# A state-space stage behind a gather of expert rows: rows mixed by VectorE instead of TensorE, and one logarithm a row of softplus

## The chip, the cores and the metric

The kernel runs on one core of a Trainium2 chip. The metric is the device time of one execution in microseconds; of several executions the median counts. All data is float32.

## What is computed

The reference is a two-layer network on x of shape (4, 512, 512): four batch rows of 512 tokens with 512 channels. The part that matters here is the end of layer 0 (a mixture of 16 experts, 4 for each token) and the start of layer 1's state-space block:

```python
# layer 0: the 4 chosen experts of each token, weighted and added to x
y0 = jnp.zeros_like(xf)
y, _ = lax.scan(step, y0, (Wg, Wu, Wd, coeff.T))      # y + expert(xf) * weight
x = x + (y + z).reshape(shape)
# layer 1: r is a gated recurrence of x's side input, times sigmoid(x)
u = conv1d(r, conv_w) + conv_b                        # 4 taps, per channel
x_dbl = einsum('bld,ed->ble', u, xproj_w)             # dt (128), Bm (16), Cm (16)
delta = softplus(einsum('blr,dr->bld', dt, dtproj_w) + dtproj_b)
deltaA = exp(delta[..., None] * -exp(A_log))          # 16 states a channel
h = deltaA * h + delta * Bm * u                       # scan over tokens
y = einsum('bdn,bn->bd', h, Cm) + u * D_skip
x = x + y
```

## The kernel before

Channels lie on the 128 partitions: x is kept in SBUF as 16 blocks of 128 channels by 512 tokens, four blocks (c = 0 to 3) for each batch row b. The change touches one function, state_space (L1325 to L1701), in which each engine has its own program and the engines meet at semaphores.

**Gather and mixing.** The experts' results lie in DRAM, sorted by expert. There are 16 tiles t of 128 tokens, four for each batch row (tt = t % 4). For each tile GpSimd issues four gathers (L1413), one for each chosen expert k, into the buffers of tile position tt; it fills a position again when TensorE has done with it (d_done, L1411). VectorE makes four diagonal matrices of the tile's weights (L1689). TensorE's combine(t) (L1428) multiplies the gathered rows with these diagonals: for each c four matmuls over k add up in PSUM, which weights, sums and transposes at once. When the four tiles of a row are there, VectorE adds the row to x (add, L1612), ScalarE takes the sigmoid of x (L1532), and VectorE multiplies the gate into R (gated, L1618).

**Preparation of a row.** Four convolutions by matmuls with diagonals of the taps (convolve, L1441) give u (L1539). project_dt (L1453) gives dtT. For each c, delta_of (L1459) multiplies dtT by the weights into the one PSUM bank ps_w, and softplus (L1545) is abs, relu, exp(-abs) and log(1 + .) on ScalarE, with VectorE's addition at the end (delta_of, L1624). project_bc (L1466) gives the 32 rows of Bm and Cm. Row 0 is prepared ahead of the scan loop: in the program of TensorE its convolutions stand behind tiles 9 to 12, project_dt behind tile 13, and the four products of delta_of behind all tiles. Row b+1 is prepared within row b's loop.

**Scan loop.** For each row, VectorE first computes du = delta * u (L1647). Then come 16 iterations n, one for each state (m = 16 b + n). TensorE spreads Bm's row n over all partitions (spread, L1472, always two iterations ahead), VectorE multiplies it by du (injection, L1641) and scans (L1637), ScalarE computes the decays (L1573), GpSimd multiplies the states by Cm's row (L1422), and TensorE adds the product into ps_y (L1496). At n = 0 TensorE first puts the four skip products u * D_skip there (L1492), which has to wait until VectorE has taken the row before out of ps_y: take (L1630), in its program behind n = 1 of the next row. The work on row b+1 is written out by hand behind certain n: on TensorE n = 1 to 4 convolve, 5 project_dt, 6 to 9 delta_of, 12 project_bc; on ScalarE n = 3 to 6 convolved, 7 low_rank, 8 to 11 softplus, 15 input_output; on VectorE n = 8 to 11 the additions.

## Time and profile before

| | |
|---|---|
| median of 3 runs | 2718.12 us (2712.49 to 2723.4) |
| the profiled execution | 2715.91 us, span 2714.4 us |
| granted TensorE clock, mean | 0.922 |
| PE busy | 2162.9 us (80%) |
| DVE busy | 1845.7 us (68%) |
| ACT busy | 973.8 us (36%) |
| POOL busy | 536.0 us (20%) |

PE is TensorE, DVE VectorE, ACT ScalarE, POOL GpSimd. The stage that is changed runs from about 1668 us of the span to about 2366; in it the shares are other than over the whole span. A matmul of float32 shows as two records, so x8 are four matmuls. Idle time stands in square brackets behind an instruction, with the work that ended it. Where ScalarE needs another table of functions, the load is a row of its own (ACT_TABLE_LOAD).

### The profile page before, as it was taken

What the parts mean: (1) busy time and instruction counts of PE and PEld (TensorE: products, weight loads), DVE (VectorE), ACT (ScalarE), POOL (GpSimd) and SP (SyncE); (2) the same over time, 40 slices, a digit from 0 to 9 for tenths busy, and PEclk for the clock granted to TensorE, in tenths of its full rate; (3) what the DMA queues carried; (4) which work ended last, traced back from release to release, by engine and by line L of the source; (5) the groups of instructions that cost most, each with busy time, mean ns of one, the idle gap of its engine ahead of it and who ended that gap; (6) DMA issues with size and microseconds to landing.
All of it is one profiled execution on the core that took longest, in us unless ns stands there. A gap on an engine that the chain in (4) does not pass through costs nothing. (4 is left out here: it accounts for less than half of the span.)

```text
span 2714.4 us, 27237 instructions
## 1 busy us (share of the span) xinstructions
PE 2162.9 (80%) x8342; PEld 1125.0 (41%) x8343; DVE 1845.7 (68%) x2475; ACT 973.8 (36%) x1787; POOL 536.0 (20%) x322
## 2 busy tenths in 40 slices
PE   0579999958999788799899997848697967588882
PEld 0245555433634354455455554713232322233331
DVE  8799999941421387688588612249989899638766
ACT  1366666641200133243244321155444443223320
POOL 0100000001126101100100003615555555400000
PEclk9989999988999899899899998969898988789896
DMA  2513223112014434423522214601100110120001
GB/s 89 188 42 125 72 85 110 32 49 87 0 67 181 155 124 168 164 93 117 189 93 93 85 66 173 178 23 32 32 30 30 31 32 31 34 95 11 21 16 31
DMA packets 115021, 221.93 MB, mean 82 GB/s; under 512 B 11760, under 2 KB 28656, under 8 KB 114928
## 3 DMA queue, kind: packets, MB, share of 16 engines
q1 hardware_dynamic: 95216, 152.58, 16.7%
q0 software_dynamic: 19712, 68.17, 7.2%
q8 instruction: 51, 0.84, 0.1%
q14 instruction: 42, 0.34, 0.0%
HBM read 140.89 MB, written 79.82 MB: 81 GB/s over the span
## 5 line engine op out<-in xcount | busy, mean ns | idle before, releaser
L1422 POOL TENSOR_TENSOR v_hC<-v_h,v_c 128x2048 f32<-128x2048 f32 x64 | 295.2, 4612 | 307.7 <-DVE v_h L1637 285.6
L1637 DVE TENSOR_TENSOR_SCAN v_h<-v_dA,bank 128x512 f32<-128x512 f32 x256 | 311.2, 1216 | 30.5 <-ACT v_dA L1573 16.7
L1496 PE MATMUL bank<-v_hC,ident 128*128 128x512 f32 x512 | 262.2, 661 | 4.0 <-POOL v_hC L1422 4.0
L1221 PE MATMUL bank<-wd,hT 128*128 (+1 forms) x480 | 232.9, 623 | 1.1 <-DVE hT L1295 1.1
L1200 PE MATMUL bank<-wg,xgT 128*128 x640 | 209.7, 471 | 16.2 <-DMA wd<-in_WdT 15.6
L1573 ACT ACTIVATE v_dA<-v_delta,v_A 128x512 f32<-128x512 f32 x256 | 163.1, 710 | 158.0 <-DVE v_h L1637 157.9
L1206 PE MATMUL bank<-wu,xgT 128*128 x640 | 202.6, 459 | 0.0
L1641 DVE TENSOR_TENSOR bank<-v_dut,bank 128x512 f32<-128x512 f32 x256 | 171.8, 694 | 21.9 <-PE bank L1478 13.4
L1478 PE MATMUL bank<-v_bcT,ident 128*128 128x512 f32 x128 | 82.8, 734 | 115.8 <-DVE bank L1641 115.1
L1496 PEld LDWEIGHTS bank<-v_hC,ident 128*128 128x128 f32 x512 | 110.9, 217 | 154.8 <-issue 149.5
L1200 PEld LDWEIGHTS bank<-wg,xgT 128*128 128x128 f32 x640 | 122.8, 194 | 115.1 <-issue 65.7
L1257 ACT ACTIVATE xgT<-bank 128x512 f32<-128x512 f32 x80 | 47.8, 597 | 303.7 <-PE bank L1193 303.7
L655 ACT ACTIVATE prob<-bank,nmax 128x128 f32<-128x128 f32 (+3 forms) x256 | 131.5, 530 | 43.8 <-DVE nmax L731 43.7
L1206 PEld LDWEIGHTS bank<-wu,xgT 128*128 128x128 f32 x640 | 115.4, 190 | 51.0
L491 PE MATMUL bank<-at_r,at_wq 128*128 128x512 f32 x128 | 62.8, 636 | 79.1 <-DMA at_wq<-in_Wq 79.1
L1221 PEld LDWEIGHTS bank<-wd,hT 128*128 128x128 f32 (+1 forms) x480 | 90.3, 202 | 85.3 <-issue 85.0
L169 POOL TENSOR_TENSOR wka_p<-wka_eu,wka_f 128x512 f32<-128x512 f32 x28 | 36.9, 1319 | 437.1 <-ACT wka_eu L164 437.1
L542 PE MATMUL bank<-ident,prob 128*128 128x128 f32 x640 | 95.3, 289 | 34.7 <-ACT prob L655 33.2
L665 ACT ACTIVATE probT<-bank 128x512 f32<-128x512 f32 (+1 forms) x176 | 90.1, 559 | 74.8 <-PE bank L542 41.5
L731 DVE TENSOR_REDUCE nmax<-bank 128x1 f32<-128x128 f32 (+3 forms) x256 | 106.1, 476 | 9.4 <-PE bank L524 9.2
L916 PE MATMUL bank<-m_R,sg 128*128 128x512 f32 (+3 forms) x192 | 89.6, 610 | 25.4 <-DMA sd<-in_SdT 23.3
L216 DVE RECIPROCAL wkb_back<-wkb_df 128x256 f32<-128x256 f32 x64 | 107.7, 1724 | 1.1
(300 smaller groups left out, 3802.1 us busy)
## 6 DMA issues: line engine op xcount, KB each, us to landing
Xe_scratch<-zeros SPq DMA_DIRECT2D x16, 1280.0 KB, 11.5
xg<-Xe_scratch SPq DMA_DIRECT2D x80, 256.0 KB, 2.8
Ye_scratch<-ys SPq DMA_DIRECT2D x80, 256.0 KB, 2.0
v_c<-C_scratch SPq DMA_DIRECT2D x64, 256.0 KB, 3.1
wg<-in_WgT POOLq DMA_DIRECT2D x16, 704.0 KB, 6.1
wu<-in_WuT POOLq DMA_DIRECT2D x16, 704.0 KB, 7.2
wkb_f<-in_f SPq DMA_DIRECT2D x32, 256.0 KB, 2.8
wd<-in_WdT POOLq DMA_DIRECT2D x16, 512.0 KB, 7.9
```

Of the source, the lines that this page charges most:

```text
L216: own(dve.reciprocal(db[:, half], w["df"][:, half]))
L542: mm = pe.transpose(ps_t[q % 2][:, at:at + P], prob[hh][:, kb * P:kb * P + P], ident[:])
L655: act.activation(prob[hh][:, 0:n], ps_s[hh][:, 0:n], ACT.Exp, bias=nmax[:, hh:hh + 1], accum_out=rsum[grp % 2][:, qt, hh:hh + 1]).then_inc ...
L731: dve.tensor_reduce(nmax[:, heads], banks[:, heads, 0:n], AX.X, ALU.max, negate=True).then_inc(a_nm, 1)
L1200: mm = pe.matmul(ps_g[p][:, 0:I], xgT[p][:, c, :], wg[:, bass.ds(par * GW + c * I, I)], start=c == 0, stop=c == NC - 1)
L1206: mm = pe.matmul(ps_u[p][:, 0:I], xgT[p][:, c, :], wu[:, bass.ds(par * GW + c * I, I)], start=c == 0, stop=c == NC - 1)
L1221: mm = pe.matmul(ps_y[:], hT[p][0:w, j, :], wd[0:w, bass.ds(par * DW + j * C, C)], start=j == 0, stop=j == len(IJ) - 1)
L1422: pool.tensor_tensor(hC[m % 2][:], h[m % 2][:], ring[m % RING][:].rearrange("p (o t) -> p o t", o=1).to_broadcast([P, NC, T]), ALU.mult).t ...
L1496: mm = pe.matmul(ps_y[c][:], ident[:], hC[m % 2][:, c, :], start=False, stop=n == NS - 1, skip_group_check=True)
L1573: ins = act.activation(dA[m % 2][:, c, :], delta[b % 2][:, c, :], ACT.Exp, scale=A[:, c, n:n + 1])
L1637: return dve.tensor_tensor_scan(h[m % 2][:, c, :], dA[m % 2][:, c, :], ps_d[c % 2][:], 0.0, ALU.mult, ALU.add)
L1641: return dve.tensor_tensor(ps_d[c % 2][:], du[:, c, :], ps_b[:], ALU.mult)
```

## The change

The four gathered rows are weighted and summed by VectorE, into a buffer `mixed` for each tile position: one tensor_scalar and three scalar_tensor_tensor, each waiting for the one before. TensorE transposes the sum, four transposes a tile. GpSimd waits for VectorE (d_mix) before it fills a position again. The additions to x, the gates, the convolutions, project_dt and delta_of of row 0 stand behind earlier tiles. Softplus keeps exp(-abs) of the four chunks in delta and the relus in a buffer of four chunks; one logarithm over 2048 columns and one addition a row end it, and delta_of's next product waits for the chunk's relu only. In the loop the skip products move behind n = 1, and the convolutions, project_dt, delta_of and their ScalarE parts one iteration further; the logarithm and the addition stand at n = 13.

```diff
@@ buffers
-        soft = [sb(f"v_soft{j}", [P, T], stack=st) for j in range(2)]
-        relu = [sb(f"v_relu{j}", [P, T], stack=st) for j in range(2)]
+        relu = sb("v_relu", [P, NC, T], stack=st)
...
-        dg = [[dA[j % 2][:, j // 2, k * P:(k + 1) * P] for k in range(TOPK)] for j in range(NT)]
+        mixed = [dA[j % 2][:, j // 2, :] for j in range(NT)]
@@ GpSimd
-                        pool.wait_ge(d_done[p], ZERO + t // NT)
+                        pool.wait_ge(d_mix[p], ZERO + t // NT * TOPK)
@@ TensorE
-                    pe.wait_ge(d_y[tt], 16 * TOPK * (b + 1))
-                    pe.wait_ge(d_dg[tt], ZERO + TOPK * (b + 1))
+                    pe.wait_ge(d_mix[tt], ZERO + TOPK * (b + 1))
                     if tt == 0 and b:
                         pe.wait_ge(d_x, ZERO + b * NC)
                     for c in range(NC):
-                        for k in range(TOPK):
-                            mm = pe.matmul(ps_y[c][:, tt * P:tt * P + P], yk[tt][k][:, c * P:c * P + P], dg[tt][k],
-                                           start=k == 0, stop=k == TOPK - 1)
+                        mm = pe.transpose(ps_y[c][:, tt * P:tt * P + P], mixed[tt][:, c * P:c * P + P], ident[:])
                     mm.then_inc(d_done[tt], 1)
...
                 def delta_of(b, c):
                     if c:
-                        pe.wait_ge(v_dl, ZERO + b * NC + c)
+                        pe.wait_ge(v_soft, ZERO + (b * NC + c - 1) * 3 + 2)
...
                                 pe.wait_ge(d_x, ZERO + NB * NC)
-                            for c in range(NC):
-                                pe.matmul(ps_y[c][:], ddiag[:, c, :], u[:, c, :], start=True, stop=False,
-                                          skip_group_check=True)
                         pe.wait_ge(v_hc, ZERO + m + 1)
                         for c in range(NC):
-                            mm = pe.matmul(ps_y[c][:], ident[:], hC[m % 2][:, c, :], start=False, stop=n == NS - 1,
+                            mm = pe.matmul(ps_y[c][:], ident[:], hC[m % 2][:, c, :], start=n == 0, stop=n == NS - 1,
                                            skip_group_check=True)
                         mm.then_inc(v_y, 1)
+                        if n == 1:
+                            for c in range(NC):
+                                mm = pe.matmul(ps_y[c][:], ddiag[:, c, :], u[:, c, :], start=False, stop=False,
+                                               skip_group_check=True)
+                            mm.then_inc(v_skip, 1)
                         if b + 1 < NB:
-                            if 1 <= n < 1 + NC:
-                                convolve(b + 1, n - 1)
-                            elif n == 5:
+                            if 2 <= n < 2 + NC:
+                                convolve(b + 1, n - 2)
+                            elif n == 6:
                                 project_dt(b + 1)
-                            elif 6 <= n < 6 + NC:
-                                delta_of(b + 1, n - 6)
+                            elif 7 <= n < 7 + NC:
+                                delta_of(b + 1, n - 7)
...
                     combine(t)
-                    if 9 <= t < 9 + NC:
-                        convolve(0, t - 9)
-                    elif t == 13:
+                    if 7 <= t < 7 + NC:
+                        convolve(0, t - 7)
+                    elif t == 11:
                         project_dt(0)
-                for c in range(NC):
-                    delta_of(0, c)
+                    elif t >= 12:
+                        delta_of(0, t - 12)
@@ ScalarE
+                        act.wait_ge(v_skip, ZERO + b)
...
-                    act.activation(soft[c % 2][:], ps_w[:], ACT.Abs, bias=cvec[:, 1, c:c + 1]).then_inc(v_soft, 1)
-                    act.activation(relu[c % 2][:], ps_w[:], ACT.Relu, bias=cvec[:, 1, c:c + 1]).then_inc(v_soft, 1)
+                    act.activation(delta[b % 2][:, c, :], ps_w[:], ACT.Abs, bias=cvec[:, 1, c:c + 1]).then_inc(v_soft, 1)
+                    act.activation(relu[:, c, :], ps_w[:], ACT.Relu, bias=cvec[:, 1, c:c + 1]).then_inc(v_soft, 1)
                     act.wait_ge(v_soft, ZERO + i * 3 + 2)
-                    act.activation(soft[c % 2][:], soft[c % 2][:], ACT.Exp, scale=-1.0).then_inc(v_soft, 1)
-                    act.wait_ge(v_soft, ZERO + i * 3 + 3)
-                    act.activation(ps_w[:], soft[c % 2][:], ACT.Ln, bias=1.0).then_inc(v_ln, 1)
+                    act.activation(delta[b % 2][:, c, :], delta[b % 2][:, c, :], ACT.Exp, scale=-1.0).then_inc(v_soft, 1)
+
+                def logarithm(b):
+                    act.wait_ge(v_soft, ZERO + (b + 1) * NC * 3)
+                    act.activation(delta[b % 2][:], delta[b % 2][:], ACT.Ln, bias=1.0).then_inc(v_ln, 1)
...
-                            if 3 <= n < 3 + NC:
-                                convolved(b + 1, n - 3)
-                            elif n == 7:
+                            if 4 <= n < 4 + NC:
+                                convolved(b + 1, n - 4)
+                            elif n == 8:
                                 low_rank(b + 1)
-                            elif 8 <= n < 8 + NC:
-                                softplus(b + 1, n - 8)
+                            elif 9 <= n < 9 + NC:
+                                softplus(b + 1, n - 9)
+                            elif n == 13:
+                                logarithm(b + 1)
...
-                for b in range(NB - 2):
-                    sigmoid(b)
-                for c in range(NC):
+                sigmoid(0)
+                convolved(0, 0)
+                sigmoid(1)
+                for c in range(1, NC):
                     convolved(0, c)
                 low_rank(0)
+                softplus(0, 0)
                 sigmoid(NB - 2)
-                for c in range(NC):
+                for c in range(1, NC):
                     softplus(0, c)
+                logarithm(0)
                 sigmoid(NB - 1)
@@ VectorE
-                def delta_of(b, c):
-                    dve.wait_ge(v_ln, ZERO + b * NC + c + 1)
-                    if c == 0 and b >= 2:
-                        dve.wait_ge(v_da, ZERO + (b - 1) * NS)
-                    dve.tensor_tensor(delta[b % 2][:, c, :], relu[c % 2][:], ps_w[:], ALU.add).then_inc(v_dl, 1)
+                def delta_of(b):
+                    dve.wait_ge(v_ln, ZERO + b + 1)
+                    dve.tensor_tensor(delta[b % 2][:], relu[:], delta[b % 2][:], ALU.add).then_inc(v_dl, 1)
...
-                        if b + 1 < NB and 8 <= n < 8 + NC:
-                            delta_of(b + 1, n - 8)
+                        if b + 1 < NB and n == 13:
+                            delta_of(b + 1)
...
-                    for k in range(TOPK):
-                        dve.tensor_scalar(dg[p][k], ident[:], wkk[:, t, k:k + 1], None, ALU.mult).then_inc(d_dg[p], 1)
-                    if t % NT == NT - 1 and b:
+                    dve.wait_ge(d_y[p], 16 * TOPK * (b + 1))
+                    dve.tensor_scalar(mixed[p], yk[p][0], wkk[:, t, 0:1], None, ALU.mult).then_inc(d_mix[p], 1)
+                    for k in range(1, TOPK):
+                        dve.wait_ge(d_mix[p], ZERO + TOPK * b + k)
+                        dve.scalar_tensor_tensor(mixed[p], yk[p][k], wkk[:, t, k:k + 1], mixed[p], ALU.mult, ALU.add
+                                                 ).then_inc(d_mix[p], 1)
+                    if p == 0 and b:
                         add(b - 1)
-                    if t % NT == 0 and b >= 2:
-                        gated(b - 2)
-                gated(NB - 2)
+                    if p == 2 and b:
+                        gated(b - 1)
                 add(NB - 1)
-                for c in range(NC):
-                    delta_of(0, c)
+                delta_of(0)
                 gated(NB - 1)
```

## Rows read from the trace of the kernel before

**Rows 1.** The page, costliest groups (line, engine, operation, tiles, count, busy and mean, idle before).

```profile
L1637 DVE TENSOR_TENSOR_SCAN v_h<-v_dA,bank 128x512 f32<-128x512 f32 x256 | 311.2, 1216 | 30.5 <-ACT v_dA L1573 16.7
```

**Rows 2.** The instructions of L1413, the gathers: durations in ns min/median/max, first and last start.

```profile
L1413 POOL DMA_INDIRECT v_h<-Ye_scratch,posk x32: 995/999/1095, 1668.9 to 1743.3; - x32
...
L1413 POOL DMA_INDIRECT v_hC<-Ye_scratch,posk x32: 995/999/1960, 1679.7 to 1753.7; - x32
...
DMA to landing us min/median/max: 3.4/3.9/7.7
```

**Rows 3.** Time line, last tiles to first injection (start, duration, engine, line, operation, idle before).

```profile
1762.03 7.31 PE L1437 MATMUL bank<-v_dA,v_hC 128*128 128x128 f32 x64
...
1776.13 2.07 PE L1464 MATMUL bank<-v_dtT,v_dw 128*128 128x512 f32 x2 [5.93 <-DVE v_delta L1628]
...
1778.83 0.68 ACT L1552 ACTIVATE v_relu<-bank,v_cvec 128x512 f32<-128x512 f32 x1
...
1781.47 1.28 ACT L1556 ACT_TABLE_LOAD   x1
...
1782.76 0.60 ACT L1556 ACTIVATE bank<-v_soft 128x512 f32<-128x512 f32 x1
...
1800.24 6.37 PE L1469 MATMUL bank<-v_u,v_xw 128*32 128x512 f32 x8 [6.02 <-DVE v_delta L1628]
...
1800.69 1.91 ACT L1532 ACTIVATE v_sigx<-X 128x2048 f32<-128x2048 f32 x1
...
1802.70 2.35 DVE L1622 SCALAR_TENSOR_TENSOR v_R<-v_R,tfs,v_sigx 128x2048 f32<-128x2048 f32 x1 [2.60 <-ACT v_sigx L1532]
...
1804.97 2.29 DVE L1647 TENSOR_TENSOR v_dut<-v_delta,v_u 128x2048 f32<-128x2048 f32 x1
...
1808.58 1.29 DVE L1641 TENSOR_TENSOR bank<-v_dut,bank 128x512 f32<-128x512 f32 x2 [1.32 <-PE bank L1478]
```

**Rows 4.** Time line of VectorE in the scan loop, first injections of some iterations.

```profile
1873.15 1.29 DVE L1641 TENSOR_TENSOR bank<-v_dut,bank 128x512 f32<-128x512 f32 x2
...
1909.51 1.29 DVE L1641 TENSOR_TENSOR bank<-v_dut,bank 128x512 f32<-128x512 f32 x2
...
1972.33 1.29 DVE L1641 TENSOR_TENSOR bank<-v_dut,bank 128x512 f32<-128x512 f32 x2 [2.20 <-PE bank L1478]
...
1980.10 1.29 DVE L1641 TENSOR_TENSOR bank<-v_dut,bank 128x512 f32<-128x512 f32 x2
...
2111.25 1.29 DVE L1641 TENSOR_TENSOR bank<-v_dut,bank 128x512 f32<-128x512 f32 x2 [3.41 <-PE bank L1478]
...
2150.96 1.29 DVE L1641 TENSOR_TENSOR bank<-v_dut,bank 128x512 f32<-128x512 f32 x2
...
2197.72 1.29 DVE L1641 TENSOR_TENSOR bank<-v_dut,bank 128x512 f32<-128x512 f32 x2
```

**Rows 5.** Time line in the scan loop: multiplication behind a du, skip products of row 2.

```profile
1942.67 6.38 POOL L1422 TENSOR_TENSOR v_hC<-v_h,v_c 128x2048 f32<-128x2048 f32 x1 [5.26 <-DVE v_h L1637]
...
2100.31 6.61 PE L1492 MATMUL bank<-v_u,v_ddiag 128*128 128x512 f32 x8 [3.62 <-DVE X L1634]
```

**Rows 6.** VectorE instructions of 512 columns elsewhere, and a block's transposes, and a convolution.

```profile
L183 DVE TENSOR_SCALAR wkb_ekv<-wkb_f x32: 416/422/429, 911.8 to 1517.7; 128x512 f32<-128x512 f32 x32
...
L208 DVE SCALAR_TENSOR_TENSOR wkb_df<-wkb_df,wkb_par,wkb_eu x32: 750/751/753, 936.7 to 1527.8; 128x512 f32<-128x512 f32 x32
...
1647.39 0.60 PE L1193 MATMUL bank<-ident,xg 128*128 128x128 f32 x4
...
1730.25 3.60 PE L1449 MATMUL bank<-v_R,v_diag 128*128 128x512 f32 x8
```

**Rows 7.** Time line, a gather beside a gate.

```profile
1708.73 2.34 DVE L1622 SCALAR_TENSOR_TENSOR v_R<-v_R,tfs,v_sigx 128x2048 f32<-128x2048 f32 x1
...
1709.98 1.96 POOL L1413 DMA_INDIRECT v_hC<-Ye_scratch,posk  x1 [0.30 <-issue]
```

**Rows 8.** Busy us of PE, PEld, DVE, ACT, POOL (counts); TensorE clock; DMA share; GB/s.

```profile
1680.00:1690.00 10.00, 9.15 (x58) 9.18 (x59) 3.12 (x16) 0.00 (x0) 7.85 (x8) 0.68 1.04 390
```

More of the change, by code:

```diff
@@ L1340, in state_space @@
     v_g = [sem(f"v_g{b}") for b in range(NB)]
-    v_w, v_soft, v_ln = (sem(n) for n in ("v_w", "v_soft", "v_ln"))
+    v_w, v_soft, v_ln, v_skip = (sem(n) for n in ("v_w", "v_soft", "v_ln", "v_skip"))
     v_b, v_db = sem("v_b"), sem("v_db")
@@ L1345, in state_space @@
     v_own = sem("v_own")
-    d_dg, d_done = ([sem(f"{n}{j}") for j in range(NT)] for n in ("d_dg", "d_done"))
+    d_mix, d_done = ([sem(f"{n}{j}") for j in range(NT)] for n in ("d_mix", "d_done"))
     d_y = [g["plain_sem"](f"d_y{j}") for j in range(NT)]
@@ L1466, in project_bc @@
                 def project_bc(b):
-                    pe.wait_ge(v_dl, ZERO + b * NC + NC)
+                    pe.wait_ge(v_soft, ZERO + (b * NC + NC - 1) * 3 + 2)
                     for c in range(NC):
@@ L1566, in row @@
                 def row(b):
-                    act.wait_ge(v_dl, ZERO + b * NC + NC)
+                    act.wait_ge(v_dl, ZERO + b + 1)
                     for n in range(NS):
@@ L1644, in row @@
                     dve.wait_ge(v_u, ZERO + b * NC + NC)
-                    dve.wait_ge(v_dl, ZERO + b * NC + NC)
+                    dve.wait_ge(v_dl, ZERO + b + 1)
                     own.sync()
```

7 lines of the change are left out of this document (5 added, 2 removed).

## Prediction

> **What bounds the kernel now.** I read the page first, then the time line of the state-space stage, then single lines. On the page the scans of L1637 are the largest VectorE group [rows 1]; the stage that holds them begins with the gather of expert rows and ends with the last scan, and only this stage is edited. It has two parts.
>
> The first is a prologue. GpSimd issues 64 gathers, the first at 1668.9 and the last at 1753.7 us, so one every 84.8 / 63 = 1.35 us; each is busy about 1.0 and its data lands 3.9 us later in the median [rows 2]. The last rows are there at 1753.7 + 1.0 + 3.9 = 1758.6. But TensorE, which mixes the rows by matmuls with diagonal matrices, is behind: its last two tiles run from 1762.03 for 7.31 us [rows 3]. Then come four softplus chunks, strictly one after another, each with two loads of ScalarE tables (1.28 us a load); each next product waits for VectorE's addition of the chunk before. Then project_bc (6.37 us), with the last gate and du beside it, and the first injection of the scan loop at 1808.58 [rows 3]. What the reader is to see: 50 us lie between the last gathered row and the first injection.
>
> The second part is the scan loop, bound by VectorE: an iteration with nothing in its way takes 1980.10 - 1972.33 = 7.77 us [rows 4]. Two places are longer. Where the softplus of row b+1 is woven in, four iterations of row 0 take 1909.51 - 1873.15 = 36.36 us, 5.3 more than 4 x 7.77, and five iterations of row 2 take 2197.72 - 2150.96 = 46.76, 7.9 more [rows 4]: ScalarE, which loads tables twice a chunk, delivers the decays late (most of the 16.7 us in [rows 1]). And at n=3 VectorE waits for TensorE, 2.20 us in row 1 and 3.41 in row 2 [rows 4]: after take(), TensorE first does the four skip products of L1492 (6.61 us) [rows 5], then those of n=0, then the spread that VectorE needs.
>
> **The change, part by part.** *Mixing.* The diagonals (L1689) and 16 matmuls a tile go. Each tile gets one tensor_scalar of 0.42 us and three scalar_tensor_tensor of 0.75, in sum 2.67 us on VectorE, and four transposes, 0.60 us where the expert blocks do the same [rows 6]. A tile's four gathers take 4 x 1.35 = 5.4 us, so VectorE keeps up, also with an add (four operations as long as an injection, 4 x 0.65) or a gate (2.35) behind a tile [rows 3]. GpSimd now waits for VectorE's mixing of the tile four before: it has three tiles, 16 us, against 1.0 + 3.9 + 2.67. That wait costs nothing; if VectorE fell 8 us behind, all later gathers would move. SP's queue keeps its order.
>
> *What the mixing does to the gather* no row shows at this size. The nearest: while a 2.34 us scalar_tensor_tensor ran from 1708.73, the gather issued at 1709.98 took 1.96 us, 0.96 more than usual, and ended 0.87 after it [rows 7]. So a gather that starts inside such an instruction waits for its end. Below, nothing (each start falls into a gap); above, two starts in each of 15 bursts wait a whole 0.75: 22.5 us. I take the middle, which [rows 7] suggest: three instructions (2.25 us) meet 2.25 / 1.35 = 1.67 starts, each waits half of 0.75, so 0.63 a tile, 9.4 over 15 tiles, and 1.0 for a third gate that now falls among the gathers. The gather ends 10.4 us later; last landing 1769.0.
>
> The Trainium skill, "SBUF — State Buffer", section Who interferes with whom, says that a VectorE instruction with two SBUF inputs blocks a GpSimd instruction that reads SBUF, but infers that making DMA descriptors, which writes, goes on beside it; by that remark the 10.4 would be 0 and the sum below 2666. [Rows 7] show a gather held, so I keep the 10.4.
>
> *Prologue after it.* Convolution, dt and three softplus chunks move under the later gathers (t = 7 to 14). Behind the last landing remain: mixing 2.67; transposes at half clock 1.2; one delta product 2.07; Abs and Relu 2 x 0.68; Exp, taken as Relu, 0.68; a table 1.28 [rows 3, 6]; one logarithm over 2048 columns. That has no row; between 1.6 and 4 x 0.60 = 2.4 I take the 1.91 of the sigmoid of that size. Then the last sigmoid with its table, 3.19, the gate 2.35 and du 2.29 [rows 3]. The one addition (two SBUF inputs, as du, 2.29) lies under the sigmoid. project_bc, 6.37 from the last Relu on, with its eviction and spread ends before du; without that cover it would add about 1. Sum 18.9: first injection 1787.9 against 1808.58, **20.7 us gained**. Bounds: no gather delayed, 30. Or gathers 22.5 late and TensorE late as well: in the ten us in which it started after waiting for the first rows it had 0.68 of its clock [rows 8], and with less to do it may stay at 1.2 GHz, where a convolution of 3.60 [rows 6] takes 7.2, more than a tile's 5.4; it catches up only in part, about 5 more. Then 3.
>
> *Loop, softplus.* One logarithm table a row in place of four. ScalarE has 3 x 0.68 = 2.0 us beside the decays of n = 9 to 12, in place of 2.0 + 0.60 + 2 x 1.28 = 5.2, and the logarithm at n=13 has a whole iteration before VectorE asks for it. The excess was 5.3 + 5.3 (row 1 taken as row 0) + 7.9 = 18.5; three additions of 2.29 come in its place: **11.6 gained** (5 to 13: a slow TensorE could keep ScalarE waiting, or the old additions may have cost less than the waits). The addition reads SBUF twice, as du does; behind a du GpSimd's multiplication took 6.38 us [rows 5], and GpSimd has room for that in 7.77.
>
> *Loop, skip products moved behind n=1.* From 2100.31 to 2111.25 TensorE did two groups of four matmuls and a spread; one group (3.60 at full clock) leaves that chain, which then ends at 2107.6, when VectorE is ready at 2111.25 - 3.41 = 2107.8 [rows 4 to 6]. Of 2.20 + 3.41 + 2.8 (row 3 as their mean) = 8.4 us I take **7.5 gained** (4 to 8.4). The group now stands in n=1, where a convolution stood; the convolutions start an iteration later and so do their consumers, so that pair costs nothing. Of the new waits, v_skip and v_dl are for things long done.
>
> Sum 20.7 + 11.6 + 7.5 = 39.8. The profiled execution took 2715.91 (span 2714.4), 2.2 below the median 2718.12. 2715.9 - 39.8 = **2676** us.
>
> **Rivals.** (a) Gathers are not delayed. Prologue 30, loop 19: 2667. For it: bursts with gaps, and a gather needs the port for a moment only. Against: [rows 7].
>
> (b) TensorE becomes the bound: at 1.2 GHz through the gather, 5 us late at its end, and slow after take(), so that 4 of the 8.4 come back: 15.7 + 11.6 + 4 = 31: 2685. For it: [rows 8]. Against: it has 12 of 16 products a tile fewer.
>
> (c) The loop gives nothing, because ScalarE or TensorE makes VectorE wait elsewhere: 21: 2695. Against: both have less to do there, not more.
>
> (d) Every gather waits out a whole burst, tensor_scalar included: 16 x 2.67 = 43 us against the 31 that the prologue gains without delays, so 12 lost there and 19 gained in the loop: 2709. Against: in [rows 7] the one held gather went on with the end of the instruction. The same section of the Trainium skill's page says that a tensor_scalar in its two-port mode shuts GpSimd out for its whole length; no row here separates that.
>
> (e) Slower: the port costs both engines. If each of the 64 mixing instructions held a gather for the 0.96 of [rows 7], 61 us, and the three additions in the loop stood behind a multiplication of 6.38 each [rows 5], 19, that is 80 against 31 + 19: 2746. It decides from 50 / 64 = 0.8 us an instruction on; one of 0.75 can hardly do that.
>
> **How the numbers follow.** Forecast 0.55 (its own range 2668 to 2686), (a) 0.15, (b) 0.15, (c) 0.09, (d) 0.04, (e) 0.02. The bounds of the terms (3 to 30, 5 to 13, 4 to 8.4) reach from 2665 to 2704. The range 2660 to 2694 takes in the forecast, (a) and (b), with a few us for the spread of runs (2712.49 to 2723.4 before), and leaves out (c), (d) and (e), 0.15. A measurement here tells about 0.5% from no change, 13.6 us. Faster: forecast and (a) to (c), 0.94; same: (d), 0.04; slower: (e), 0.02.
>
> **What would show it.** Right: the last gather about 10 us later, many of the gathers near 1.4 us and none near 3; first injection near 1788; one pair of table loads a row in the loop; iterations n = 9 to 12 at 7.77 and n = 13 at about 10; no wait over 1 us at n=3. Wrong: gathers of 2 us throughout; softplus that waits for TensorE at the end of the prologue; scans that wait for decays in n = 9 to 13; an addition of 4 us or more.

## The result, and the profile after

The changed kernel takes 2674.93 us (median of four runs, 2669.22 to 2676.76) against 2715.3 us; the ratio is 0.985, with an interval of 0.981 to 0.988. It is faster by 1.5%, about the forecast. But the two stretches that the change touches became shorter by more than the forecast, and the part that it does not touch hid the difference that time. Both are shown below.

Three stretches make this plain: from the start to the first gather; the *prologue* from the first gather's start to the first injection; the *loop* from there to the first injection of the last iteration. The rest of the span follows.

| profiled execution | before | changed | difference |
|---|---|---|---|
| start to first gather | 1668.9 | 1681.4 | +12.5 |
| prologue | 139.6 | 112.3 | -27.3 |
| loop | 536.7 | 510.2 | -26.5 |
| rest of the span | 369.2 | 371.3 | +2.1 |
| span | 2714.4 | 2675.2 | -39.2 |

On the page of the changed kernel this group answers to [rows 1] (line, engine, operation, tiles, count, busy and mean, idle before). L1644 is the scan; this is its group alone.

```profile
L1644 DVE TENSOR_TENSOR_SCAN v_h<-v_dA,bank 128x512 f32<-128x512 f32 x256 | 311.2, 1216 | 15.8 <-ACT v_dA L1577 0.9
```

The scans are as long as before; their idle time fell from 30.5 to 15.8 us, and of the 16.7 us for which they waited for ScalarE's decays (the factors exp(delta * A) of the scan) 0.9 are left.

The gathers, L1412 now, answer to [rows 2] (durations in ns min/median/max, first and last start):

```profile
L1412 POOL DMA_INDIRECT v_h<-Ye_scratch,posk x32: 995/1002/2742, 1681.4 to 1759.2; - x32
...
L1412 POOL DMA_INDIRECT v_hC<-Ye_scratch,posk x32: 994/1002/1274, 1692.0 to 1769.8; - x32
...
DMA to landing us min/median/max: 3.5/3.9/7.5
```

The median gather is as before. From the first start to the last end they take 1769.8 + 1.0 - 1681.4 = 89.4 us, 3.6 more than before.

The time line from the last gather to the first injection answers to [rows 3]:

```profile
1766.07 0.69 ACT L1553 ACTIVATE v_delta<-bank,v_cvec 128x512 f32<-128x512 f32 x1 [7.71 <-PE bank L1460]
...
1769.78 0.99 POOL L1412 DMA_INDIRECT v_hC<-Ye_scratch,posk  x1 [0.30 <-issue]
...
1774.87 0.48 DVE L1696 TENSOR_SCALAR v_dA<-v_hC,wkk 128x512 f32<-128x512 f32 x1
...
1777.76 0.72 PEld L1434 LDWEIGHTS bank<-ident,v_dA 128*128 128x128 f32 x4 [3.56 <-DVE v_dA L1699]
...
1778.67 1.92 PE L1460 MATMUL bank<-v_dtT,v_dw 128*128 128x512 f32 x2
...
1780.62 0.69 ACT L1553 ACTIVATE v_delta<-bank,v_cvec 128x512 f32<-128x512 f32 x1 [2.88 <-PE bank L1460]
...
1782.57 1.28 ACT L1560 ACT_TABLE_LOAD   x1
...
1783.86 1.91 ACT L1560 ACTIVATE v_delta<-v_delta 128x2048 f32<-128x2048 f32 x1
...
1785.80 2.29 DVE L1635 TENSOR_TENSOR v_delta<-v_relu,v_delta 128x2048 f32<-128x2048 f32 x1 [4.31 <-ACT v_delta L1560]
...
1787.08 1.91 ACT L1530 ACTIVATE v_sigx<-X 128x2048 f32<-128x2048 f32 x1
...
1789.10 2.35 DVE L1631 SCALAR_TENSOR_TENSOR v_R<-v_R,tfs,v_sigx 128x2048 f32<-128x2048 f32 x1 [1.00 <-ACT v_sigx L1530]
...
1791.37 2.28 DVE L1654 TENSOR_TENSOR v_dut<-v_delta,v_u 128x2048 f32<-128x2048 f32 x1
...
1793.69 1.29 DVE L1648 TENSOR_TENSOR bank<-v_dut,bank 128x512 f32<-128x512 f32 x2
```

The first product of softplus is done by 1766.07, before the last gather is issued (1769.78). The last tile's mixing begins at 1774.87, about 4 us after that gather's end; transposes, the fourth delta product, Abs, Relu, Exp, one table, one logarithm of 1.91 us, sigmoid, gate and du follow. From 1774.87 to 1793.69 these are 18.8 us. TensorE is not late at this point: it has waited 3.56 us for the mixing.

The first injections of iterations in the loop answer to [rows 4]; the first three lines are of row 0 (n = 10, 14 and 15), the others of row 1 (n = 1, 3 and 4):

```profile
1871.39 1.29 DVE L1648 TENSOR_TENSOR bank<-v_dut,bank 128x512 f32<-128x512 f32 x2
...
1904.49 1.28 DVE L1648 TENSOR_TENSOR bank<-v_dut,bank 128x512 f32<-128x512 f32 x2
...
1912.32 1.29 DVE L1648 TENSOR_TENSOR bank<-v_dut,bank 128x512 f32<-128x512 f32 x2 [0.17 <-PE bank L1474]
...
1929.99 1.29 DVE L1648 TENSOR_TENSOR bank<-v_dut,bank 128x512 f32<-128x512 f32 x2
...
1947.71 1.29 DVE L1648 TENSOR_TENSOR bank<-v_dut,bank 128x512 f32<-128x512 f32 x2
...
1955.49 1.29 DVE L1648 TENSOR_TENSOR bank<-v_dut,bank 128x512 f32<-128x512 f32 x2
```

From n = 10 to n = 14 pass 1904.49 - 1871.39 = 33.10 us, four times 7.77 and 2.0 for the addition behind n = 13. There is no wait at n = 3: 1955.49 - 1947.71 = 7.78, and no bracket.

### The profile page after: what moved, and what is told of

It reads as the page before. It is cut to its first block and busy times, and to the rows that moved or that the text cites. A ratio compares the mean times of both kernels' runs of the same rounds, so it can differ in the third digit from the quotient of the medians.

```text
span 2675.2 us, 26288 instructions
## 1 busy us (share of the span) xinstructions
PE 2120.1 (79%) x7894; PEld 1075.6 (40%) x7895; DVE 1875.2 (70%) x2463; ACT 942.2 (35%) x1753; POOL 545.1 (20%) x322
## 5 line engine op out<-in xcount | busy, mean ns | idle before, releaser
L1421 POOL TENSOR_TENSOR v_hC<-v_h,v_c 128x2048 f32<-128x2048 f32 x64 | 300.6, 4697 | 244.8 <-DVE v_h L1644 244.8
L1644 DVE TENSOR_TENSOR_SCAN v_h<-v_dA,bank 128x512 f32<-128x512 f32 x256 | 311.2, 1216 | 15.8 <-ACT v_dA L1577 0.9
L1489 PE MATMUL bank<-v_hC,ident 128*128 128x512 f32 x512 | 261.4, 659 | 15.4 <-DVE X L1641 10.6
L1221 PEld LDWEIGHTS bank<-wd,hT 128*128 128x128 f32 (+1 forms) x480 | 91.5, 205 | 87.4 <-issue 87.1
L1292 DVE COPY hT<-bank 128x256 f32<-128x256 f32 x80 | 33.6, 420 | 110.0 <-PE bank L1214 110.0
## 6 DMA issues: line engine op xcount, KB each, us to landing
Xe_scratch<-zeros SPq DMA_DIRECT2D x16, 1280.0 KB, 11.6
```

What stands on the lines that cost most here:

```text
L1221: mm = pe.matmul(ps_y[:], hT[p][0:w, j, :], wd[0:w, bass.ds(par * DW + j * C, C)], start=j == 0, stop=j == len(IJ) - 1)
L1421: pool.tensor_tensor(hC[m % 2][:], h[m % 2][:], ring[m % RING][:].rearrange("p (o t) -> p o t", o=1).to_broadcast([P, NC, T]), ALU.mult).t ...
L1489: mm = pe.matmul(ps_y[c][:], ident[:], hC[m % 2][:, c, :], start=n == 0, stop=n == NS - 1, skip_group_check=True)
L1644: return dve.tensor_tensor_scan(h[m % 2][:, c, :], dA[m % 2][:, c, :], ps_d[c % 2][:], 0.0, ALU.mult, ALU.add)
```

## The experiments

All variants keep the code ahead of the first gather and behind the last row as it is. This table has the same stretches for all of them; the time is the median, the ratio is to runs of the kernel before beside it (medians of 2715 to 2721 us).

| kernel | first gather to last gather's end | prologue | loop | time | ratio, interval |
|---|---|---|---|---|---|
| before | 85.8 | 139.6 | 536.7 | 2715.3 | 1 |
| changed | 89.4 | 112.3 | 510.2 | 2674.9 | 0.985 (0.981 to 0.988) |
| mixing alone | 91.5 | 150.1 | 536.2 | 2730.7 | 1.005 (1.003 to 1.007) |
| mixing, additions early | 90.3 | 140.5 | 535.8 | 2719.0 | 1.001 (0.999 to 1.003) |
| logarithm alone | 85.7 | 122.9 | 522.0 | 2688.0 | 0.989 (0.985 to 0.992) |
| skip products alone | 86.2 | 139.6 | 521.3 | 2701.5 | 0.993 (0.991 to 0.996) |
| changed, row 0 prepared late | 90.4 | 134.5 | 509.9 | 2688.0 | 0.989 (0.985 to 0.992) |
| changed, sum in PSUM | 85.3 | 108.1 | 509.7 | 2663.5 | 0.980 (0.977 to 0.984) |
| that, addition on GpSimd, du first | 86.3 | 108.8 | 505.3 | 2658.0 | 0.979 (0.977 to 0.982) |

### Mixing alone

The kernel before, with the mixing lines of the change and nothing else:

```diff
-                    for k in range(TOPK):
-                        dve.tensor_scalar(dg[p][k], ident[:], wkk[:, t, k:k + 1], None, ALU.mult).then_inc(d_dg[p], 1)
+                    dve.tensor_scalar(mixed[p], yk[p][0], wkk[:, t, 0:1], None, ALU.mult).then_inc(d_mix[p], 1)
+                    for k in range(1, TOPK):
+                        dve.wait_ge(d_mix[p], ZERO + TOPK * b + k)
+                        dve.scalar_tensor_tensor(mixed[p], yk[p][k], wkk[:, t, k:k + 1], mixed[p], ALU.mult, ALU.add
+                                                 ).then_inc(d_mix[p], 1)
...
-                        for k in range(TOPK):
-                            mm = pe.matmul(ps_y[c][:, tt * P:tt * P + P], yk[tt][k][:, c * P:c * P + P], dg[tt][k],
-                                           start=k == 0, stop=k == TOPK - 1)
+                        mm = pe.transpose(ps_y[c][:, tt * P:tt * P + P], mixed[tt][:, c * P:c * P + P], ident[:])
```

Expected:

> Only the mixing is taken over from the change: VectorE's weighted sum and four transposes a tile; row 0's preparation stays behind the same tiles as before, softplus and the loop stay as before. Stretches: prologue from the first gather's start to the first injection (139.7 us before, 112.3 in the changed kernel), loop from the first to the last iteration's first injection (536.7 before, 510.2 changed). Theory (the parts are in series, and mixing alone only removes TensorE's lag behind the gather): the gather takes about 89 in place of 86, the last tile is transposed at about 97 after the first gather in place of 100, then the four softplus chunks need their 39.5 as before: prologue about 137, loop about 537, so 3 us faster than before. Rival (mixing by itself is what makes the prologue short): prologue under 125. Of the stretch ahead of the first gather, in which no instruction differs (1668.9 before, 1681.4 changed): one theory is chance of the execution, so that it scatters over a dozen us here too; the other is that it goes with the program, so that it is near 1681 in kernels that hold this mixing.

Measured: prologue 150.1, 10.5 longer than before, loop 536.2. The part that the title names first makes the kernel slower when it stands alone. The time line of this kernel shows why (L1686 the first mixing instruction of a tile, L1613 the additions to x, L1435 the transposes):

```profile
1716.96 0.49 DVE L1686 TENSOR_SCALAR v_dA<-v_hC,wkk 128x512 f32<-128x512 f32 x1 [2.65 <-DMA v_hC<-Ye_scratch,posk]
...
1719.72 2.47 DVE L1613 TENSOR_TENSOR X<-X,bank 128x512 f32<-128x512 f32 x4
...
1722.34 3.65 PE L1435 MATMUL bank<-ident,v_dA 128*128 128x128 f32 x16 [21.45 <-DVE X L1613]
...
1743.22 2.47 DVE L1613 TENSOR_TENSOR X<-X,bank 128x512 f32<-128x512 f32 x4
...
1745.84 1.94 PE L1435 MATMUL bank<-ident,v_dA 128*128 128x128 f32 x8 [19.85 <-DVE X L1613]
```

VectorE mixes tile 7 (the fourth of row 1) from 1716.96 and only then adds row 0 to x; TensorE's next tile, the fifth, needs the banks that this addition empties and has waited for it since tile 3. It goes on at 1722.34, with four tiles (x16) at once, and again at 1745.84. In sum, by the waits of the prologue (engine, line, waited for, us in total, times, longest), in the kernel before and then here:

```profile
PE bank L1437 <- DVE X L1616: 6.9, 2, 3.5
```

```profile
PE bank L1435 <- DVE X L1613: 50.0, 3, 21.4
```

Before, VectorE's diagonals needed no gathered data, so its program ran ahead, and the addition behind a row's fourth tile came in time. With the mixing every instruction behind a tile waits for that tile's gathers, and all that stood behind it is late by as much: additions, sigmoids, gates, convolutions. Neither theory had this; both the 137 and the "under 125" fell.

### Mixing, with the additions and gates early

```diff
-                    if t % NT == NT - 1 and b:
+                    if p == 0 and b:
                         add(b - 1)
-                    if t % NT == 0 and b >= 2:
-                        gated(b - 2)
-                gated(NB - 2)
+                    if p == 2 and b:
+                        gated(b - 1)
```

Expected:

> Mixing alone once more, with one thing more from the change: the additions to x and the gates stand behind the first and third tile of the next row (in the kernel with mixing alone they stood behind its fourth and fifth, and the prologue took 150.1 us). Convolutions, softplus and loop as before. Theory (with VectorE mixing, everything in VectorE's program waits for the gathers of the tile ahead of it, so an addition behind a row's fourth tile comes a whole row of gathers late, and TensorE's next tile, which needs the bank, stands behind it): TensorE no longer waits 9 to 20 us for additions, the prologue falls to about 137, as forecast for mixing alone. Rival (it is TensorE's clock, at half through that gather, that lengthened the prologue): it stays above 145.

Measured: 140.5, 9.6 less, and the time is that of the kernel before. So most of the loss was the place of the additions, and the clock was not its main cause: the granted clock was 0.5 (1.2 GHz) for at least the first 60 us of the gather in both. The 137 was missed by 3.5, and the time line shows where:

```profile
1758.39 2.32 DVE L1689 SCALAR_TENSOR_TENSOR v_dA<-v_hC,wkk,v_dA 128x512 f32<-128x512 f32 x3
...
1765.27 2.35 DVE L1619 SCALAR_TENSOR_TENSOR v_R<-v_R,tfs,v_sigx 128x2048 f32<-128x2048 f32 x1 [4.55 <-ACT v_sigx L1529]
...
1767.54 0.48 DVE L1686 TENSOR_SCALAR v_dA<-v_hC,wkk 128x512 f32<-128x512 f32 x1
...
1771.34 1.91 PE L1461 MATMUL bank<-v_dtT,v_dw 128*128 128x512 f32 x2
```

A gate waits for its sigmoid until 1765.27 and stands ahead of the last tile's mixing, which begins at 1767.54 although its gathers were issued by 1760.8 and need about 4 us; then the four chunks of softplus start at 1771.34, one after another as before.

### One logarithm alone

```diff
-                        pe.wait_ge(v_dl, ZERO + b * NC + c)
+                        pe.wait_ge(v_soft, ZERO + (b * NC + c - 1) * 3 + 2)
...
-                    act.activation(ps_w[:], soft[c % 2][:], ACT.Ln, bias=1.0).then_inc(v_ln, 1)
+                def logarithm(b):
+                    act.wait_ge(v_soft, ZERO + (b + 1) * NC * 3)
+                    act.activation(delta[b % 2][:], delta[b % 2][:], ACT.Ln, bias=1.0).then_inc(v_ln, 1)
...
-                        if b + 1 < NB and 8 <= n < 8 + NC:
-                            delta_of(b + 1, n - 8)
+                        if b + 1 < NB and n == 12:
+                            delta_of(b + 1)
```

Expected:

> Only the softplus part is taken over: one logarithm and one addition a row, the next delta product waits for the relu of the chunk before; in the loop the logarithm and the addition stand at n=12. Theory: in the prologue a chunk takes 2.07 + 1.27 and hand-overs, about 3.5, in place of 8.0, then one Exp 0.6, one table and logarithm 3.2, the last sigmoid 3.2, gate 2.35, du 2.3: first injection 26 after the last tile in place of 39.5, prologue about 126. Loop: 18.6 of waits around the softplus go, 3 x 2.0 of additions come, about 524. Together some 26 us. Rival: ScalarE's decays stay late, so that the loop keeps over 530; the waits then come from TensorE's products and not from the tables. The stretch ahead of the first gather: near 1669 if it goes with the program, anywhere from 1665 to 1685 if it is chance.

Measured: prologue 122.9 (126 expected), loop 522.0 (524). The waits of VectorE in its loop:

```profile
DVE bank L1646 <- PE bank L1477: 11.4, 6, 3.4
...
DVE v_h L1642 <- ACT v_dA L1577: 2.9, 3, 1.0
```

The decays (L1642) make it wait 2.9 us, three times at the convolutions, in place of 16.7 in [rows 1]. What is left is the wait for TensorE's spread (L1646), which this part does not touch. The rival falls: what made the decays late was the work that went, the two table loads and the logarithm of each chunk (1.28, 0.60 and 1.28 us on ScalarE) and the wait of the next product for VectorE's addition; which of these it was, no run separates. As the chunks of row 0 no longer wait for logarithm and addition, 16.7 us of the prologue go too, 3.2 more than expected.

### Skip products alone

```diff
-                            for c in range(NC):
-                                pe.matmul(ps_y[c][:], ddiag[:, c, :], u[:, c, :], start=True, stop=False,
-                                          skip_group_check=True)
                         pe.wait_ge(v_hc, ZERO + m + 1)
...
+                        if n == 1:
+                            for c in range(NC):
+                                mm = pe.matmul(ps_y[c][:], ddiag[:, c, :], u[:, c, :], start=False, stop=False,
+                                               skip_group_check=True)
...
```

Expected:

> Only the skip products move behind n=1, with the convolutions, project_dt, delta_of and their ScalarE and VectorE parts one iteration later. Theory: the three waits at n=3 (2.20, 3.41, 3.02 us) go, nothing else: loop about 528, prologue as before 139.7, so 8 us. Rival: TensorE, now dense in n=1 to 6 in place of 0 to 5, makes VectorE wait there for what it lost at n=3: loop over 533.

Measured: loop 521.3, 15.4 shorter, nearly twice the 8 us. Waits of VectorE in the loop, for the spread in the kernel before (its loop behind the very first injection) and then here:

```profile
DVE bank L1641 <- PE bank L1478: 12.0, 6, 3.4
```

```profile
DVE v_h L1640 <- ACT v_dA L1576: 11.6, 8, 2.0
...
DVE v_delta L1631 <- ACT bank L1559: 2.7, 3, 1.9
...
DVE bank L1644 <- PE bank L1478: 0.5, 1, 0.5
```

The waits for the spread (L1644) are gone, the 0.5 left is at the very first injection, and not only those at n = 3 went: in the kernel before, the same wait came at n = 15 of rows 0 and 1, behind project_bc (iterations of 9.78 and 8.47 us in place of 7.77), and these 2.7 us went as well. So did the 0.84 us a row at the convolutions. The waits of softplus (L1640, L1631) mostly stayed: together 14.3 us, of which 1.3 are at the first scan. The rival, that TensorE's dense stretch takes the gain back one iteration later, falls.

### The changed kernel with row 0 prepared late

```diff
-                    if 7 <= t < 7 + NC:
-                        convolve(0, t - 7)
-                    elif t == 11:
+                    if 9 <= t < 9 + NC:
+                        convolve(0, t - 9)
+                    elif t == 13:
                         project_dt(0)
-                    elif t >= 12:
-                        delta_of(0, t - 12)
+                for c in range(NC):
+                    delta_of(0, c)
```

The additions, gates and sigmoids went back to their old places with it. Expected:

> The changed kernel with row 0's additions, gates, convolutions, project_dt and the four delta products put back behind the tiles where they stood before; mixing, one logarithm and the loop as changed. Theory (parts in series): mixing alone gave 150.1, one logarithm took 16.7 off the prologue of before, so about 133 in place of 112.3; loop 510 as in the changed kernel. Rival (early preparation matters little once TensorE has no mixing to do): under 118.

Measured: 134.5, loop 509.9. The waits of its prologue have the additions again:

```profile
PE bank L1434 <- DVE X L1623: 48.6, 3, 20.8
```

The rival, under 118, falls. So 22.2 of the 27.3 us of the prologue hang on where row 0's additions and preparation stand. This does not make mixing on VectorE the reason for them: one logarithm alone, with the mixing on TensorE, reached 122.9, so mixing and early places together bring 10.6 more. Early places with the mixing left on TensorE were not tested.

### The running sum in PSUM

```diff
-                    dve.tensor_scalar(mixed[p], yk[p][0], wkk[:, t, 0:1], None, ALU.mult).then_inc(d_mix[p], 1)
+                    part = psum[5 + t % 2]
+                    dve.tensor_scalar(part[:], yk[p][0], wkk[:, t, 0:1], None, ALU.mult).then_inc(d_mix[p], 1)
...
-                        dve.scalar_tensor_tensor(mixed[p], yk[p][k], wkk[:, t, k:k + 1], mixed[p], ALU.mult, ALU.add
-                                                 ).then_inc(d_mix[p], 1)
+                        dve.scalar_tensor_tensor(part[:] if k < TOPK - 1 else mixed[p], yk[p][k], wkk[:, t, k:k + 1],
+                                                 part[:], ALU.mult, ALU.add).then_inc(d_mix[p], 1)
```

Expected:

> The changed kernel, but the running sum of the mixing lies in a PSUM bank until the last of the four instructions writes SBUF, so that none of them has two SBUF inputs and the first has no SBUF output. Theory (a VectorE instruction with two SBUF inputs holds a gather that starts inside it): the gathers of 1.2 to 1.3 us beside the mixing go back to 1.0; from the first gather's start to the last one's end 87 in place of 89.4, the three gates still cost about 1 each; prologue 110 in place of 112.3; 2 us faster than the changed kernel. Rival (it is the descriptor making that VectorE's work in general disturbs, or the first, one-input instruction that does it): the gather keeps 89.

Measured: the gather takes 85.3, the prologue 108.1, 4.2 less than the changed kernel. Its gathers:

```profile
L1412 POOL DMA_INDIRECT v_h<-Ye_scratch,posk x32: 994/998/2130, 1673.8 to 1747.7; - x32
...
L1412 POOL DMA_INDIRECT v_hC<-Ye_scratch,posk x32: 994/998/1001, 1684.4 to 1758.1; - x32
```

No gather into v_hC exceeds 1.001 us (1.274 in the changed kernel), and of all 64 only two, each beside a gate, take over 1.1 us: 1.90 and 2.13. The gates still have two SBUF inputs. With the same number of VectorE instructions, 0.75 us each now for all four, the holding is gone, though 27 gathers started inside a scalar_tensor_tensor and 10 inside a tensor_scalar. Twelve of the 27 started inside the last of a tile's three, which reads one buffer in SBUF and the bank and writes SBUF; for example:

```profile
1721.60 0.75 DVE L1700 SCALAR_TENSOR_TENSOR v_dA<-v_hC,wkk,bank 128x512 f32<-128x512 f32 x1
...
1721.80 0.99 POOL L1412 DMA_INDIRECT v_h<-Ye_scratch,posk  x1 [0.30 <-issue]
```

So the holding came from the second SBUF input, or for the first instruction from its SBUF output, not from VectorE being busy. Of the 4.1 us by which the gather is shorter than in the changed kernel, 0.7 are chance: its gates held two gathers for less this time.

### The sum in PSUM, with the addition on GpSimd and du ahead of the last gate

```diff
+                    if b + 1 < NB and n in (13, 14):
+                        half = slice(0, NC // 2) if n == 13 else slice(NC // 2, NC)
+                        if n == 13:
+                            pool.wait_ge(v_ln, ZERO + b + 2)
+                        pool.tensor_tensor(delta[(b + 1) % 2][:, half], relu[:, half], delta[(b + 1) % 2][:, half],
+                                           ALU.add).then_inc(v_dl, 1)
...
                     dve.tensor_tensor(du[:], delta[b % 2][:], u[:], ALU.mult).then_inc(v_du, 1)
+                    if b == 0:
+                        gated(NB - 1)
...
```

Expected:

> The kernel with the running sum in PSUM, and two things more: the addition that ends softplus in the loop is made by GpSimd, in two halves behind its multiplications of n=13 and n=14, and row 0's du stands ahead of the last gate. Theory: VectorE loses 3 x 2.0 us in the loop (509.7 to 503.7) while GpSimd, 4.5 us busy in an iteration of 7.77, takes 2.3 more in two of them; du no longer waits 1.0 us behind the gate that waits for the sigmoid: prologue 107. Together 7 us faster than with the sum in PSUM alone. Rival (GpSimd's addition ends too late for du, or holds VectorE's two-input instructions): the loop keeps 509 or more.

Measured: loop 505.3, 4.4 less than with the sum in PSUM alone, prologue 108.8 where 107 was expected (two gathers beside gates took 2.30 and 2.78 us this time). GpSimd at the end of row 0, the two additions at L1429:

```profile
1881.23 4.53 POOL L1421 TENSOR_TENSOR v_hC<-v_h,v_c 128x2048 f32<-128x2048 f32 x1 [3.24 <-DVE v_h L1653]
...
1885.72 2.35 POOL L1429 TENSOR_TENSOR v_delta<-v_relu,v_delta 128x1024 f32<-128x1024 f32 x1
...
1889.31 4.51 POOL L1421 TENSOR_TENSOR v_hC<-v_h,v_c 128x2048 f32<-128x2048 f32 x1 [1.25 <-DVE v_h L1653]
...
1893.78 2.34 POOL L1429 TENSOR_TENSOR v_delta<-v_relu,v_delta 128x1024 f32<-128x1024 f32 x1
...
1898.62 6.38 POOL L1421 TENSOR_TENSOR v_hC<-v_h,v_c 128x2048 f32<-128x2048 f32 x1 [2.50 <-DVE v_h L1653]
```

The additions of 2.35 us fit between the multiplications, and the rival falls. The loop lost 4.4 and not 6.0, since VectorE waited 1.94 us for TensorE's spread at n = 15 of row 0. This kernel has the lowest median, 2658.0 us, but whole times do not separate it from the two next (2663.5, and 2663.0 for the changed kernel's third time below); the stretches do: prologue and loop are together 614.1 in place of the changed kernel's 622.5 us, 8.4 less, of which 4.7 came with the sum in PSUM (108.1 + 509.7 = 617.8).

### The changed kernel and the kernel before once more

Unaltered kernels, for the 12.5 us in the stretch that no part of the change touches.

Expected of the changed kernel:

> The changed kernel itself, unaltered. Its stretches should repeat, 112.3 and 510.2 within 1 us each. The open point is the stretch ahead of the first gather, whose instructions are the same in all kernels here: 1668.9 before, 1681.4 in the changed kernel, 1666.4 to 1677.5 in the four others. Theory (chance of the build or the execution): it comes out elsewhere between 1665 and 1682, and the time by as much. Rival (the changed program lengthens it): 1680 or more again.

Expected of a third time:

> The changed kernel a third time, for one open point: its two prologue and loop stretches are together 54 us shorter than before's, but its nine times so far have a median only 44 below. Take from each kernel's median its prologue and loop: before leaves 2041.8 us, the seven variants 2040.6 to 2045.7, the changed kernel 2052.4 and, run again, 2049.7. Theory (chance of the execution, which also moved the stretch ahead of the first gather from 1681.4 to 1668.7 between two executions of it): this time the median leaves 2041 to 2047, so it is 2663 to 2669. Rival (something of the changed program lengthens the stretches that it does not touch): 2049 or more again, a median of 2671 or more.

Expected of the kernel before:

> The kernel before, unaltered. Prologue 139.6 and loop 536.7 should repeat within 1 us each, since both are set by waits and not by the clock; the stretch ahead of the first gather should again lie between 1663 and 1682. If loop or prologue differ by 3 us or more from one execution to the next, the parts of this study are uncertain by as much.

Measured: 2670.66 and 2662.95 us for the changed kernel (ratios 0.984 and 0.980), 2722.63 for the kernel before (1.001). The first starts of the gathers, changed kernel twice, then before:

```profile
L1412 POOL DMA_INDIRECT v_h<-Ye_scratch,posk x32: 995/1010/2752, 1668.7 to 1746.1; - x32
```

```profile
L1412 POOL DMA_INDIRECT v_h<-Ye_scratch,posk x32: 997/1006/2749, 1677.3 to 1756.1; - x32
```

```profile
L1413 POOL DMA_INDIRECT v_h<-Ye_scratch,posk x32: 994/998/1092, 1677.3 to 1751.6; - x32
```

Prologue and loop repeat within 1.6 us: 111.6 and 509.4, 113.2 and 510.3; 139.7 and 536.6 before. The stretch ahead of the first gather does not: 1681.4, 1668.7 and 1677.3 for one and the same kernel, 1668.9 and 1677.3 for the kernel before. The rival falls with the third time: its median less prologue and loop is 2663.0 - 623.5 = 2039.5 us, where the first two times left 2052.4 and 2049.7 and the other kernels 2039 (before) to 2046 (sum in PSUM). So a fixed cost of 8 us or more falls; one of a few us is not excluded by three times. The traces show what the scatter goes along with. TensorE's granted clock over the first 1660 us, taken in windows of 10 us, was 0.962 in the mean where the stretch ahead was shortest (1663.2) and 0.947 and 0.948 where it was longest (1679.4 and 1681.4); over the twelve traces lost clock and length have a correlation of 0.94. Why the clock was granted differently stays open.

## Why the prediction was right, and where its terms were not

**The sum** was 39.8 us and the medians show 40.4, but this is partly luck: prologue and loop give 53.8, and the stretch ahead, by chance, and the end took 14.6 of it back in the profiled execution. Over three times the ratio was 0.985, 0.984 and 0.980, and the medians lay 40.4, 47.5 and 58.0 us below those of the kernel before beside them; the forecast time of 2676 lies above 11 of the 14 runs, as its undersized terms would have it.

**Prologue, forecast 20.7, measured 27.3.** The structure was right: with the preparation under the gather, only the last tile's chain is left behind the last landing. Forecast 18.9 us (the listed terms add up to 19.0), measured from the mixing's start 18.8. The term that was mis-sized is the gather's delay: 10.4 forecast, 3.6 measured (the same sum with 3.6 would have given 27.5). The mechanism was the one named: a gather that starts inside a two-input instruction waits for its end, as these lines of the changed kernel show:

```profile
1716.60 0.48 DVE L1696 TENSOR_SCALAR v_dA<-v_h,wkk 128x512 f32<-128x512 f32 x1
...
1716.77 1.17 POOL L1412 DMA_INDIRECT v_hC<-Ye_scratch,posk  x1 [0.30 <-issue]
...
1717.12 2.33 DVE L1699 SCALAR_TENSOR_TENSOR v_dA<-v_h,wkk,v_dA 128x512 f32<-128x512 f32 x3
...
1718.25 1.27 POOL L1412 DMA_INDIRECT v_hC<-Ye_scratch,posk  x1 [0.30 <-issue]
```

The three from 1717.12 stand 0.79 apart; the second holds the gather of 1718.25, which ends 0.86 us after it. Over the whole gather, 22 starts fell inside a scalar_tensor_tensor, near the 25 forecast. But six of them came within its first 0.05 us, and these gathers took 1.0 us as ever. The other 16 came 0.34 to 0.61 us after its start, and each of these gathers ended 0.86 to 0.88 after its end. So a held gather loses the rest of the instruction less 0.13 us, as [rows 7] already had it (0.87 against the usual 1.0); the forecast's "half of 0.75" left that out. The loss was at most 0.27 and in sum 2.8 us. Three gathers that started 0.12 to 0.26 us into a tensor_scalar, as that of 1716.77, ended 0.86 to 0.87 after it and lost 0.5 more. Together the mixing cost 3.3 us and not 9.4. The gates cost 0.8 more than before (the third came behind the last gather, but one of the other two held its gather for longer), and other gathers took 0.5 less.

Why no start fell between 0.05 and 0.34 us into an instruction was not tested. In part the two queues set each other's phase: a held gather's end and the pause behind it put the next start 0.87 + 0.30 = 1.17 us behind the holding instruction, which is about 0.35 into the second instruction after it, and there seven of the 16 stand.

The prediction weighed a remark of the Trainium skill here, "SBUF — State Buffer", section Who interferes with whom, marked there as inferred: that an instruction with two SBUF inputs would not disturb the making of DMA descriptors. These runs speak against it for gathers: 16 are held in the changed kernel, and none by the mixing when the second input lies in PSUM. That agrees with the rule of the same section itself, if a gather, whose row numbers (posk) lie in SBUF, is counted as an instruction that reads SBUF.

**What the prediction did not see in the prologue.** It costed the mixing as work that VectorE "keeps up" with. It does, but the gain hangs on the additions and gates moving with it: left in place, they make TensorE wait 50 us and the kernel slower. The prediction counted their duration behind a tile, not their place in VectorE's program once that program waits for data.

**Loop, softplus, forecast 11.6; the part alone gave 14.7.** The excess of n = 8 to 11, 18.5 us, went whole, as forecast. The additions cost 2.0 each in the period and not 2.29, and the first iteration, 8.96 us long before, lost 1.2 that the prediction had not counted. The 1.0 left over lies in small changes of other waits.

**Loop, skip products, forecast 7.5; the part alone gave 15.4.** The 8.6 us at n = 3 went. The step that failed is "so that pair costs nothing", which put the effect of the later places on other waits at nothing: the edit, the moved skip products and the later places of convolutions, project_dt and delta_of together, also took away the short waits at the convolutions (2.5) and those behind project_bc (2.7), and 1.5 of softplus. Both parts together give 26.5, less than 14.7 + 15.4 = 30.1, since they partly remove the same waits: 1.5 of softplus and 1.3 behind project_bc are in both.

**The rivals.** (a), gathers that the mixing does not delay, is what the PSUM variant made of it; its prologue gained 31.5 where (a) had 30. (b) and (c) did not come: TensorE had 0.5 of its clock (1.2 GHz) for the first 50 of the gather's 89 us, but at its end it waited for the mixing, and the loop kept its gain. (d) and (e) are refuted: beside the mixing no gather took over 1.27 us, and an addition lengthened the loop by 2.0. What (d) left open, whether a tensor_scalar holds gathers too, the runs answer: it did with SBUF output, and did not with PSUM output. Two gathers of the changed kernel were longer (1.96 and 2.74), both beside gates:

```profile
1747.74 2.35 DVE L1631 SCALAR_TENSOR_TENSOR v_R<-v_R,tfs,v_sigx 128x2048 f32<-128x2048 f32 x1
...
1748.21 2.74 POOL L1412 DMA_INDIRECT v_h<-Ye_scratch,posk  x1 [0.30 <-issue]
```

**What the prediction said to look for** came in the loop. In the prologue three places differ: the first injection lies at 1793.69, counted from a later start (112.3 after the first gather, where 1787.9 - 1668.9 = 119.0 were forecast); the last gather starts 88.4 us after the first in place of 84.8, so 3.6 later and not 10; and the lengthened gathers reach 1.27 and not 1.4, with one of 2.74 where none near 3 was forecast.

## What to carry to other kernels

When work moves to an engine that must now wait for data, look at everything behind it in that engine's program: what ran ahead before becomes late by as much as the data, and other engines that run in order stand behind it. Compare the stretches that a change touches, not spans alone, when the rest of the kernel scatters by as much as the gain; unaltered runs tell how much that is. And if VectorE works beside gathers issued by GpSimd, a running sum in PSUM in place of SBUF can take away the holding; here it cost 0.3 us a tile on VectorE and free PSUM banks.

## What had not been expected

- The stretch ahead of the first gather varies between executions by up to 18 us over all kernels here (1663.2 to 1681.4) with the same instructions, while prologue and loop repeat within 2 us. It goes along with the clock granted to TensorE in that stretch; what sets that was not sought.
- The first of a tile's four mixing instructions, which writes PSUM in that variant, took 0.75 us where it took 0.49 into SBUF; the chain of four lengthened by some 0.3 us and the prologue still became shorter.
- VectorE's addition of 2048 columns, 2.27 us long, lengthens an iteration by 2.0 only.
- A gather beside a gate of 2.35 us took 2.74 us, 1.7 more than its usual 1.0: issued 0.47 us after the gate's start, it ended at 1750.95, 0.86 after the gate's end, as the one in [rows 7] ended 0.87 after. A held gather thus spends 0.86 to 0.88 of its usual 1.0 us after the instruction that holds it.
